# A planner's order is redrawn: landings of stores, DMA issue and early TensorE work are counted differently

## The chip, the core and the metric

The kernel runs on one core of a Trainium2 chip. The metric is the device time of one execution in microseconds (us). The engines are named as in the profile: PE (matrix products), PEld (its weight loads), DVE (VectorE), ACT (ScalarE), POOL (GpSimd) and SP (the engine whose queue issues nearly all DMAs here).

## What is computed

Two conditioned layers are applied to `x` of 4 batches x 512 tokens x 256 channels. The reference, cut to what matters (`_bitlinear` rounds its input to 8 bits by row and its weight to -1, 0, 1):

```python
# layer 0: gated recurrence, then a gated MLP; params come from cond through five bitlinears
mx = _layernorm(x) * (1 + sc_msa) + s_msa
i = _bitlinear(mx, wi, ni); f = sigmoid(_bitlinear(mx, wf, nf)); g = _bitlinear(mx, wg, ng)
o = _rmsnorm(_hgrn_scan(silu(i) * (1 - f), f), gn) * silu(g)
x = x + g_msa * _bitlinear(o, wo, no_)
x = x + g_mlp * _hgrn_mlp(_layernorm(x) * (1 + sc_mlp) + s_mlp, wm1, nm1, wm2, nm2)
# layer 1: attention of 16 heads of width 16 with a padding mask, then a GELU MLP
h = _layernorm(x) * (1 + scale_msa) + shift_msa
q, k, v = h @ qkv_w.T + qkv_b
x = x + gate_msa * (softmax(mask(q @ k.T / 4)) @ v @ proj_w.T + proj_b)
x = x + gate_mlp * (gelu((_layernorm(x) * (1 + scale_mlp) + shift_mlp) @ fc1_w.T + fc1_b) @ fc2_w.T + fc2_b)
```

## The kernel before

A prologue of some 90 us computes the conditioning and brings the weights to their ternary form. Then four batches (0 to 3) run through the same steps. Each step of each batch has a name, and the names are used below:

- **Layer 0.** `stats`, `norm_a`, `norm_b` normalise; `z_f`, `z_i`, `z_g`, `amax_*`, `scale_*`, `round_*` quantise for three products; PE turns (`zf`, `zi`, `zg`) and multiplies (`pf`, `pi`, `pg`), ACT takes the results out of PSUM (`zf_`, `pf_`, ...: a name with `_` at its end is an eviction). `d1`, `td`, `td_` are the recurrence, `o`, `sso`, `ssu`, `z_o` its norm, `w`, `pw` the output product. `m`, `G`, `Y`, `ty`, `pm` are the MLP.
- **Layer 1.** `ln2` and `xt` normalise; `k`, `q`, `v` are products. Keys and queries are split into three bf16 parts each (`k`, `kr`, `ks` and `q`, `qr`, `qs`), in two halves `c` of eight heads. Each part is stored to DRAM (`k0_out` to `k2_out`, `q0_out` to `q2_out`: lines L919 and L926, 128 KB each) and fetched back, spread over the partitions of a stack (`k0_in` to `q2_in`, line L911: three fetches for part 0, two for part 1, one for part 2, each for keys and for queries, 128 KB each). A half of a batch is thus 6 stores and 12 fetches. Only when all of a half's fetches have landed may PE form that half's scores `A` (line L1550, sixteen steps of two products each), from which DVE takes the row maxima `A_` (line L2045). The maxima go back to the stack (`nm_in`, L957); then come the scores `B` (L1576), the exponentials `B_` (ACT, L1299), `PV` (L1593) and `ot`. The rest (`a`, `pa`, `n`, `fc1`, `fc2`) is the tail.

No order is written out by hand. `plan()` runs at build time: every step has an engine, a planned duration, a `late` (what passes until another engine may use the result) and the steps it comes after. It walks through time and, on each engine that is free, takes of the steps that are ready the one with the longest way to the end. `WHEN`, the planned starts, then only sets the order: `woven` emits each engine's instructions in it. The hardware waits on semaphores, and each engine works in the order given; an instruction of SP's queue that waits holds all behind it. In the trace SP's wait for a store stands on the fetch, L911.

```python
after_of[before].append((k, step[0] != STEPS[before][0]))
...
if k not in done or done[k][STEPS[k][0] != engine] > now + 1e-6:
```

These are the two places where the plan distinguishes steps on one engine from steps on two: `done[k]` holds the end of a step and the end plus `late`, and the second is used only where the engines differ. A store and its fetch are both SP's.

Of the kernel before, what the change touches and what calls it, by code (L numbers as in the profile page):

```python
# [103 lines left out]
RANK = {"mix": (0.0,) * 4, "tail": (0.0,) * 4, "A": (0.0,) * 4, "B": (0.0,) * 4}  # L104
# [33 lines left out]
def mixer_steps(i):  # L138

    rank = RANK["mix"][i]  # L140
    sp, pool, act, pe, vec = (chain(e, i, rank) for e in ("SP", "POOL", "ACT", "PE", "DVE"))
# [12 lines left out]
        chain(e, i, rank) for e in ("POOL",) * 3 + ("DVE",) * 3 + ("PE",) * 3 + ("ACT",) * 3)  # L154
# [62 lines left out]
    gates, squares, hidden, maxes = (chain(e, i, rank) for e in ("ACT", "ACT", "DVE", "DVE"))  # L217
# [37 lines left out]
    values = chain("PE", i, rank)  # L255
# [4 lines left out]
    v_evac = chain("ACT", i, rank)  # L260
    two(v_evac, "v_", 0.6, ("xt_", 1), each=[("v",)])
    for c in range(CT):
        k_rest, q_rest, k_evac, q_evac = (chain(e, i, rank) for e in ("PE", "PE", "ACT", "DVE"))
        k_out, q_out, k_in, q_in = (chain("SP", i, rank) for _ in range(4))
        for part in range(3):
# [8 lines left out]
            q_out(f"q{part}_out", 0.37, (name, c), n=(c,), late=("DMA", 0.35, 2.2))  # L274
        last_v = [("v", 1)] if c else []
        for part in range(3):
            n = sum(p[1] == part for p in PARTS)
            k_in(f"k{part}_in", 0.6 * n, (f"k{part}_out", c), n=(c,), late=("DMA", 0.5 * n, 2.0))
            n = sum(p[0] == part for p in PARTS)
            q_in(f"q{part}_in", 0.6 * n, (f"q{part}_out", c), *last_v, n=(c,), late=("DMA", 0.5 * n, 2.0))  # L280
        chain("SP", i, rank)("rows_in", 0.9, ("xt_", 1), *last_v, n=(c,), late=("DMA", 0.1, 2.0))


def attention_steps():
# [15 lines left out]
    for i in range(BATCH):  # L300
        score_max, less_max = RANK["A"][i], RANK["B"][i]
        for k in range(NA):
            g = k // (PER // 2)
            step(pe_a, score_max, (i, "A", k), 0.42, *(stack_in(i, k // (NA // CT)) if k % (NA // CT) == 0 else []), late=0.38)
            step(dve_a, score_max, (i, "A_", k), 1.22, (i, "A", k))
            if k % (PER // 2) == PER // 2 - 1:
                step(dve_n, less_max, (i, "nm", g), 0.43, (i, "A_", k))
                step(turn, less_max, (i, "tm", g), 0.25, (i, "nm", g), late=0.2)
                two_ago = [(i, "nm_in", g - 2)] if g >= 2 else [(i - 1, "nm_in", g + 2)] if i else []
                step(act_m, less_max, (i, "tm_", g), 0.58, (i, "tm", g), *two_ago)  # L310
                step(sp, less_max, (i, "nm_in", g), 0.65, (i, "tm_", g), late=2.0)
# [1829 lines left out]
```

## Time and profile before

| what | value |
|---|---|
| time, 3 runs | 776.59 us median (774.03 to 778.68) |
| profiled execution | 776.1 us, of which the span from first to last instruction is 774.2 us |
| mean granted clock of TensorE | 0.884 |
| busy: PE, DVE, ACT, POOL | 576.1, 499.9, 412.0, 144.4 us |
| DMA | 53.95 MB, mean 70 GB/s |

Times in the rows below are in us from the span's start. A timeline row gives start, duration, engine, line, operation and tiles; at its end, in brackets, how long the engine had stood idle just before and what it waited for. Rows of SP are the issue of a DMA, not its landing. Idle time of an engine matters only where the chain of work runs through it.

### The profile page before, as it was taken

How to read it: one execution, taken by the hardware profiler on the slowest of the kernel's cores; microseconds unless marked ns; L12 is line 12 of the kernel's file. 1: busy time of each engine (PE TensorE's matmuls, PEld its weight loads, DVE VectorE, ACT ScalarE, POOL GpSimd, SP SyncE). 2: the span in 40 equal slices, each digit the busy share in tenths (PEclk: the TensorE clock that was granted, in tenths of full speed). 3: DMA queues.
4: the chain of work that ended last, by engine and by line, in shares of the span. 5: the costliest groups of instructions: out<-in, count | busy, mean ns of one | idle time of the engine just before them, and what ended most of it. 6: DMA issues, size and time to landing. Idle time of an engine off the chain costs nothing.

```text
span 774.2 us, 9495 instructions
## 1 busy us (share of the span) xinstructions
PE 576.1 (74%) x3105; PEld 320.7 (41%) x3117; DVE 499.9 (65%) x935; ACT 412.0 (53%) x783; POOL 144.4 (19%) x152
## 2 busy tenths in 40 slices
PE   0247416655578799699998579995669598998997
PEld 0246305524432243364453445852333142335476
DVE  2567478789738978588456797875986355736002
ACT  4688517555251768364776279254226366793220
POOL 1111045323520104011001442223011000002100
PEclk9999857757796999899999689998679799999999
DMA  8994330000043002420003000024111212000001
GB/s 302 418 369 157 114 127 2 1 0 1 2 136 111 2 1 80 123 77 15 0 2 126 1 0 1 1 77 148 44 35 58 68 32 93 3 2 0 0 1 55
DMA packets 26328, 53.95 MB, mean 70 GB/s; under 512 B 3856, under 2 KB 20244, under 8 KB 24360
## 3 DMA queue, kind: packets, MB, share of 16 engines
q1 hardware_dynamic: 25480, 52.53, 19.9%
q10 hardware_dynamic: 800, 0.81, 0.3%
q8 instruction: 26, 0.43, 0.2%
q14 instruction: 22, 0.18, 0.1%
HBM read 44.75 MB, written 8.45 MB: 69 GB/s over the span
## 4 chain that ended last, share of the span: by engine, by line
PE 33%; issue 27%; DVE 16%; DMA 8%; ACT 6%; POOL 3%; DVEq 3%; SPq 2%; POOLq 1%; ACTq 0%
PE ps L1466 7%; PE ps L1624 5%; PE ps L1442 4%; PE ps L1550 4%; PE ps L1455 3%; DVE negm L2045 3%; PE ps L1576 3%; DMA qparts_scratch<-arena 2%; PE ps L1593 2%; DMA kparts_scratch<-arena 2%; SPq L911 2%; PE ps L1511 2%; PE ps L1521 2%; DMA xx<-in_x 1%; DMA arena<-qparts_scratch 1%
## 5 line engine op out<-in xcount | busy, mean ns | idle before, releaser
L2045 DVE TENSOR_REDUCE negm<-ps 128x2 f32<-128x1024 f32 x128 | 153.0, 1219 | 74.7 <-PE ps L1550 74.0
L1299 ACT ACTIVATE arena<-ps 128x512 f32<-128x512 f32 x256 | 136.0, 605 | 54.0 <-PE ps L1576 53.2
L1550 PE MATMUL ps<-arena 97*128 97x512 bf16 x256 | 86.4, 432 | 44.7 <-DMA arena<-qparts_scratch 22.6
L1442 PE MATMUL ps<-ident,arena 128*128 128x128 f32 x320 | 56.2, 329 | 64.9 <-DVE arena L1870 38.3
L1576 PE MATMUL ps<-arena 99*128 99x512 bf16 x256 | 82.7, 396 | 5.7 <-DMA arena<-nmT_room 3.7
L1442 PEld LDWEIGHTS ps<-ident,arena 128*128 128x128 f32 x320 | 46.9, 172 | 78.1 <-issue 30.6
L1593 PE MATMUL ps<-arena 128*32 128x512 f32 x512 | 70.9, 623 | 0.9 <-ACT arena L1299 0.9
L1550 PEld LDWEIGHTS ps<-arena 97*128 97x128 bf16 x256 | 22.5, 102 | 95.4 <-DVE negm L2045 31.6
L1466 PE MATMUL ps<-arena,w_fc 128*128 128x512 f32 x128 | 57.6, 593 | 2.0 <-ACT arena L1185 1.1
L1624 PE MATMUL ps<-w_fc,arena 128*128 128x256 f32 x256 | 57.2, 380 | 0.7 <-ACT arena L1320 0.5
L2074 DVE TENSOR_TENSOR arena<-ps,gates 128x512 f32<-128x512 f32 x16 | 10.9, 688 | 71.2 <-PE ps L1624 57.1
L1624 PEld LDWEIGHTS ps<-w_fc,arena 128*128 128x128 f32 x256 | 48.3, 190 | 8.5 <-issue 0.9
L1576 PEld LDWEIGHTS ps<-arena 99*128 99x128 bf16 x256 | 22.7, 100 | 68.4 <-issue 33.7
L1069 POOL TENSOR_TENSOR arena<-arena,rows 128x1024 f32<-128x1024 f32 x12 | 28.3, 2364 | 66.3 <-DVE arena L2011 66.2
L1116 ACT ACTIVATE xx<-arena 128x2048 bf16<-128x2048 f32 (+4 forms) x25 | 34.4, 1375 | 11.8 <-DMA arena<-in_wa 11.8
L1159 ACT ACTIVATE arena<-arena 128x256 bf16<-128x256 f32 x48 | 19.5, 421 | 39.1 <-DVE arena L1846 38.0
L1169 ACT ACTIVATE arena<-ps 128x512 bf16<-128x512 f32 x40 | 23.0, 601 | 30.8 <-PE ps L1442 30.6
L1455 PE MATMUL ps<-tern_all,arena 128*128 128x256 bf16 x256 | 33.5, 280 | 7.8 <-issue 4.9
L1511 PE MATMUL ps<-tern_all,arena 128*128 128x512 bf16 x123 | 36.4, 425 | 3.5 <-ACT arena L1169 2.2
L1320 ACT ACTIVATE arena<-ps,cols 128x512 f32<-128x512 f32 x32 | 20.7, 695 | 28.7 <-PE ps L1466 28.5
L1466 PEld LDWEIGHTS ps<-arena,w_fc 128*128 128x128 f32 x128 | 23.7, 190 | 27.5 <-issue 25.1
L1266 ACT ACTIVATE arena<-ps,cols 128x512 bf16<-128x512 f32 x24 | 16.5, 693 | 32.6 <-PE ps L1537 20.6
(191 smaller groups left out, 991.0 us busy)
## 6 DMA issues: line engine op xcount, KB each, us to landing
arena<-in_wa SPq DMA_DIRECT2D x4, 2304.0 KB, 22.9
arena<-kparts_scratch SPq DMA_DIRECT2D x48, 128.0 KB
arena<-qparts_scratch SPq DMA_DIRECT2D x48, 128.0 KB
arena<-mod_scratch SPq DMA_DIRECT2D x8, 384.0 KB, 4.9
kparts_scratch<-arena SPq DMA_DIRECT2D x24, 128.0 KB, 2.2
qparts_scratch<-arena SPq DMA_DIRECT2D x24, 128.0 KB, 2.2
arena<-in_wm SPq DMA_DIRECT2D x1, 2048.0 KB, 10.1
xx<-in_x SPq DMA_DIRECT2D x4, 512.0 KB, 8.6
```

The lines of the kernel that those rows point to most:

```text
L1069: nc.gpsimd.tensor_tensor(sgate[s][t], y[s][:, t], rows[:, ROWS["nm2"][0]:ROWS["nm2"][1]], ALU.mult).then_inc(yn_ready[s], 1)
L1116: nc.scalar.activation(absjunk[:, c % 2, 0:e - a], flat[:, a:e], ACT.Abs, accum_out=asum[:, c:c + 1]).then_inc(abs_done, 1)
L1299: nc.scalar.activation(PR[s][:, n % 2, j, :], bank_of(i, "B", e), ACT.Exp).then_inc(bank_taken[BANK[i, "B", e]], 1)
L1442: last = nc.tensor.transpose(bank_of(i, name, c)[:, t * P:(t + 1) * P], src[:, t, c * P:(c + 1) * P], ident[:])
L1455: last = nc.tensor.matmul(bank_of(i, name, a)[:, (t % 2) * DIM:(t % 2 + 1) * DIM], xT[:, k, t * P:(t + 1) * P], w[:, k, :], start=k == 0, ...
L1466: last = nc.tensor.matmul(bank_of(i, name, n), w[:, k, n * P:(n + 1) * P], xT[:, k, :], start=k == 0, stop=k == CT - 1)
L1511: last = nc.tensor.matmul(bank_of(i, name, t, h), xq[s][:, 0, c, t * P:(t + 1) * P], tern["wm1"][:, c, at + h * 512:at + (h + 1) * 512], s ...
L1550: last = nc.tensor.matmul(banks_of(i, "A", k)[:, n % 2], QS[s][0:A_ROWS, h, t * P:(t + 1) * P], KS[s][0:A_ROWS, h, :], start=True, stop=True)
L1576: nc.tensor.matmul(bank_of(i, "B", e), KS[s][0:B_ROWS, h, kt * P:(kt + 1) * P], QS[s][0:B_ROWS, h, :], start=True, stop=True).then_inc(ban ...
L1593: last = nc.tensor.matmul(bank_of(i, "O", g)[32 * j:32 * j + 32], V[s][:, kt, g * HPG + j, :], PR[s][:, n % 2, j, :], start=kt == 0, stop= ...
L1624: last = nc.tensor.matmul(bank_of(i, "fc2", a)[:, (t % 2) * DIM:(t % 2 + 1) * DIM], gelu[s][:, k, t * P:(t + 1) * P], w_fc2[:, k, :], star ...
L2045: nc.vector.tensor_reduce(negm[:, s * HG + g, t, j:j + 2], banks_of(i, "A", k), AX.X, ALU.max, negate=True).then_inc(bank_taken[BANK[i, "A ...
```

## The change

Six edits to the plan's numbers, and a few semaphores.

- A step on SP that comes after another step on SP now waits, in the plan, for that step's landing, and the step's length of way counts it.
- Planned issue of a store goes from 0.37 to 0.6 us, and the tail of its landing from 2.2 to 1.1 us; of a fetch from 2.0 to 1.8 us; small changes at `rows_in`, `out`.
- The plan takes PE's steps 1.3 times as long until 130 us.
- `pf_` (Tanh) no longer counts as a function of the exponential's table, and a planned table load is 1.5 us instead of 1.3.
- `RANK` is given by section instead of by stage; all its values are still 0. `ready()` keeps its answer for speed.
- The stacks' arrivals have a semaphore for each slot (batch modulo 2) and half instead of one for each half. Small loads of the prologue share `ld_small`, two stored-flags become `rows_stored`, and two flags become `setup_done`.

```diff
-TABLE = {"B_": EXP, "pf_": EXP, "pi_": SILU, "pg_": SILU, "G_": SILU, "fc1_": GELU}
+TABLE = {"B_": EXP, "pi_": SILU, "pg_": SILU, "G_": SILU, "fc1_": GELU}
-TABLE_LOAD = 1.3
+TABLE_LOAD = 1.5
+ISSUE = 0.6
+SLOW_UNTIL, SLOW = 130.0, 1.3
...
-            k_out(f"k{part}_out", 0.37, (name, c), n=(c,), late=("DMA", 0.35, 2.2))
+            k_out(f"k{part}_out", ISSUE, (name, c), n=(c,), late=("DMA", 0.35, 1.1))
...
-            k_in(f"k{part}_in", 0.6 * n, (f"k{part}_out", c), n=(c,), late=("DMA", 0.5 * n, 2.0))
+            k_in(f"k{part}_in", ISSUE * n, (f"k{part}_out", c), n=(c,), late=("DMA", 0.5 * n, 1.8))
...
-    sp("out", 0.4, ("add4",), late=5.0)
+    sp("out", 0.43, ("add4",), late=7.5)
...
-            after_of[before].append((k, step[0] != STEPS[before][0]))
+            after_of[before].append((k, step[0] != STEPS[before][0] or step[0] == "SP"))
...
+                at = max(at, done[k][STEPS[k][0] != engine or engine == "SP"])
...
+            if engine == "PE" and now < SLOW_UNTIL:
+                took *= SLOW
...
-    stacks_in = [sem(f"stacks_in_{c}") for c in range(CT)]
+    stacks_in = [[sem(f"stacks_in_{s}_{c}") for c in range(CT)] for s in range(2)]
...
-                        pe.wait_ge(stacks_in[k // (NA // CT)], (i + 1) * STACKS)
+                        pe.wait_ge(stacks_in[i % 2][k // (NA // CT)], (i // 2 + 1) * STACKS)
...
-        vec.wait_ge(ld_mask, 16)
+        vec.wait_ge(ld_small, 64)
```

What moves is the order on each engine. Line numbers in the changed kernel are larger by 13 to 15: L919 becomes L934, L926 becomes L941, L911 becomes L926, L1550 becomes L1565.

SP's queue at the first half of batch 0's stack (its stores L919 and L926, its fetches L911), before:

```order
L919 DMA kparts_scratch<-arena 128x512
L911 DMA arena<-kparts_scratch 16x4096 x3
L926 DMA qparts_scratch<-arena 128x512
L911 DMA arena<-qparts_scratch 16x4096 x3
L919 DMA kparts_scratch<-arena 128x512
L926 DMA qparts_scratch<-arena 128x512
L911 DMA arena<-kparts_scratch 16x4096 x2
L911 DMA arena<-qparts_scratch 16x4096 x2
L919 DMA kparts_scratch<-arena 128x512
L926 DMA qparts_scratch<-arena 128x512
L911 DMA arena<-kparts_scratch 16x4096
L911 DMA arena<-qparts_scratch 16x4096
```

The same place in the changed kernel (stores L934 and L941, fetches L926):

```order
L934 DMA kparts_scratch<-arena 128x512
L941 DMA qparts_scratch<-arena 128x512
L926 DMA arena<-kparts_scratch 16x4096 x3
L926 DMA arena<-qparts_scratch 16x4096 x3
L934 DMA kparts_scratch<-arena 128x512
L941 DMA qparts_scratch<-arena 128x512
L934 DMA kparts_scratch<-arena 128x512
L941 DMA qparts_scratch<-arena 128x512
L934 DMA kparts_scratch<-arena 128x512
L941 DMA qparts_scratch<-arena 128x512
L926 DMA arena<-kparts_scratch 16x4096 x2
L926 DMA arena<-qparts_scratch 16x4096 x2
```

Stores now run ahead in groups: both first stores ahead of the first fetches, then four stores of this half and the first two of the other half ahead of the next fetches (the last two single fetches follow). Batch 1 has the same order, and batch 2 one much like it.

SP's queue at the first half of batch 3's stack, before:

```order
L919 DMA kparts_scratch<-arena 128x512
L911 DMA arena<-kparts_scratch 16x4096 x3
L926 DMA qparts_scratch<-arena 128x512
L911 DMA arena<-qparts_scratch 16x4096 x3
L926 DMA qparts_scratch<-arena 128x512
L911 DMA arena<-qparts_scratch 16x4096 x2
L919 DMA kparts_scratch<-arena 128x512
L911 DMA arena<-kparts_scratch 16x4096 x2
L926 DMA qparts_scratch<-arena 128x512
L911 DMA arena<-qparts_scratch 16x4096
L919 DMA kparts_scratch<-arena 128x512
L911 DMA arena<-kparts_scratch 16x4096
```

The same place in the changed kernel:

```order
L934 DMA kparts_scratch<-arena 128x512
L926 DMA arena<-kparts_scratch 16x4096 x3
L941 DMA qparts_scratch<-arena 128x512
L926 DMA arena<-qparts_scratch 16x4096 x3
L934 DMA kparts_scratch<-arena 128x512
L941 DMA qparts_scratch<-arena 128x512 x2
L934 DMA kparts_scratch<-arena 128x512
L926 DMA arena<-kparts_scratch 16x4096 x2
L926 DMA arena<-qparts_scratch 16x4096 x2
L926 DMA arena<-kparts_scratch 16x4096
L926 DMA arena<-qparts_scratch 16x4096
```

Before, each store has its own fetches right behind it, six times; now this is so for the first two, and the other four stores go out together.

ACT's queue where batches 0 and 1 meet in layer 0 (`sso0`, `ssu0` are batch 0's `sso` and `ssu`; rows with `dscale1` are batch 1's `pf_`, `pi_`, `pg_`; L1195 is its `tf_`; of the x3 row the first two are batch 0's `w_`), before:

```order
L1220 ACTIVATE arena,sso0<-ps 128x256 x4
L1169 ACTIVATE arena<-ps 128x512
L1159 ACTIVATE arena,ssu0<-arena 128x256 x4
L1169 ACTIVATE arena<-ps 128x512
L1205 ACTIVATE arena<-arena,qscale1 128x256 x4
L1169 ACTIVATE arena<-ps 128x512 x3
L1178 ACTIVATE arena<-ps,dscale1 128x256 x2
L1169 ACTIVATE arena<-ps 128x512 x2
L1178 ACTIVATE arena<-ps,dscale1 128x256 x2
L1169 ACTIVATE arena<-ps 128x512
L1178 ACTIVATE arena<-ps,dscale1 128x256 x4
L1195 ACTIVATE arena<-ps 128x512 x2
```

The same place in the changed kernel (L1169 is L1184, L1178 is L1193, L1195 is L1210; batch 0's `w_` is the last row):

```order
L1235 ACTIVATE arena,sso0<-ps 128x256 x4
L1184 ACTIVATE arena<-ps 128x512
L1193 ACTIVATE arena<-ps,dscale1 128x256 x2
L1174 ACTIVATE arena,ssu0<-arena 128x256 x4
L1184 ACTIVATE arena<-ps 128x512 x2
L1193 ACTIVATE arena<-ps,dscale1 128x256 x2
L1184 ACTIVATE arena<-ps 128x512
L1193 ACTIVATE arena<-ps,dscale1 128x256 x4
L1210 ACTIVATE arena<-ps 128x512 x2
L1193 ACTIVATE arena<-ps,dscale1 128x256 x4
L1184 ACTIVATE arena<-ps 128x512 x2
```

Batch 1's evictions up to `pg_` now stand ahead of batch 0's `w_`. On DVE, likewise, batch 1's `amax_g` now stands ahead of batch 0's `d1`, and its `scale_i` to `dscale_ig` ahead of batch 0's `o_`.

## Rows read from the trace of the kernel before

**Rows 1.** The page's chain that ended last, shares of the span by line

```profile
PE ps L1466 7%; PE ps L1624 5%; PE ps L1442 4%; PE ps L1550 4%; PE ps L1455 3%; DVE negm L2045 3%; PE ps L1576 3%; DMA qparts_scratch<-arena 2%; PE ps L1593 2%; DMA kparts_scratch<-arena 2%; SPq L911 2%; PE ps L1511 2%; PE ps L1521 2%; DMA xx<-in_x 1%; DMA arena<-qparts_scratch 1%
```

**Rows 2.** Waits of PE for DMAs at L1550: us in total, times, longest

```profile
PE ps L1550 <- DMA arena<-qparts_scratch: 22.6, 4, 6.5
PE ps L1550 <- DMA arena<-kparts_scratch: 7.7, 1, 7.7
```

**Rows 3.** Waits of SP's queue for stores at L911: us in total, times, longest

```profile
SPq L911 <- DMA kparts_scratch<-arena: 34.2, 23, 4.2
SPq L911 <- DMA qparts_scratch<-arena: 15.2, 9, 2.1
```

**Rows 4.** Timeline of SP, batch 0, first half: start, us, issue

```profile
213.55 0.32 SPq L919 DMA_DIRECT2D kparts_scratch<-arena  x1
215.25 1.82 SPq L911 DMA_DIRECT2D arena<-kparts_scratch  x3
217.12 0.58 SPq L926 DMA_DIRECT2D qparts_scratch<-arena  x1
219.45 1.75 SPq L911 DMA_DIRECT2D arena<-qparts_scratch  x3
...
225.89 0.95 SPq L919 DMA_DIRECT2D kparts_scratch<-arena  x1
...
228.82 0.49 SPq L911 DMA_DIRECT2D arena<-kparts_scratch  x1
229.35 0.59 SPq L911 DMA_DIRECT2D arena<-qparts_scratch  x1
```

**Rows 5.** Timeline, the five places where PE waits for a stack

```profile
231.88 1.04 PE L1550 MATMUL ps<-arena 97*128 97x512 bf16 x2 [4.87 <-DMA arena<-qparts_scratch]
232.96 1.23 DVE L2045 TENSOR_REDUCE negm<-ps 128x2 f32<-128x1024 f32 x1 [5.49 <-PE ps L1550]
...
324.76 1.03 PE L1550 MATMUL ps<-arena 97*128 97x512 bf16 x2 [5.96 <-DMA arena<-qparts_scratch]
325.84 1.22 DVE L2045 TENSOR_REDUCE negm<-ps 128x2 f32<-128x1024 f32 x1 [6.16 <-PE ps L1550]
...
532.22 1.04 PE L1550 MATMUL ps<-arena 97*128 97x512 bf16 x2 [6.52 <-DMA arena<-qparts_scratch]
533.29 1.23 DVE L2045 TENSOR_REDUCE negm<-ps 128x2 f32<-128x1024 f32 x1 [6.90 <-PE ps L1550]
...
571.18 1.89 PE L1550 MATMUL ps<-arena 97*128 97x512 bf16 x4 [5.23 <-DMA arena<-qparts_scratch]
572.25 2.35 DVE L2045 TENSOR_REDUCE negm<-ps 128x2 f32<-128x1024 f32 x2 [2.05 <-PE ps L1550]
...
612.96 1.03 PE L1550 MATMUL ps<-arena 97*128 97x512 bf16 x2 [7.72 <-DMA arena<-kparts_scratch]
614.04 1.23 DVE L2045 TENSOR_REDUCE negm<-ps 128x2 f32<-128x1024 f32 x1 [7.97 <-PE ps L1550]
```

**Rows 6.** Timeline of SP, the first stores of batches 1, 2 and 3

```profile
303.52 0.32 SPq L919 DMA_DIRECT2D kparts_scratch<-arena  x1
...
511.79 0.33 SPq L919 DMA_DIRECT2D kparts_scratch<-arena  x1
...
590.75 0.33 SPq L919 DMA_DIRECT2D kparts_scratch<-arena  x1
```

**Rows 7.** Timeline of layer 0, batches 0 and 1

```profile
118.70 1.67 DVE L1846 SCALAR_TENSOR_TENSOR arena<-arena,rstd 128x256 f32<-128x256 f32 x4
...
125.02 2.22 DVE L1938 SCALAR_TENSOR_TENSOR arena<-arena 128x1024 f32<-128x1024 f32 x1
...
127.16 1.21 DVE L1853 TENSOR_REDUCE amax<-arena 128x4 f32<-128x1024 f32 x1
...
142.04 1.54 ACT L1169 ACTIVATE arena<-ps 128x512 bf16<-128x512 f32 x3
...
154.21 2.33 DVE L1943 TENSOR_TENSOR_SCAN arena<-arena,ps 128x512 f32<-128x512 f32 x2 [1.28 <-PE ps L1442]
```

More of the change, by code:

```diff
@@ L103 @@
 STRETCH = 2.0
-RANK = {"mix": (0.0,) * 4, "tail": (0.0,) * 4, "A": (0.0,) * 4, "B": (0.0,) * 4}
+SECTIONS = {
+    "in": "x_in mods_in stats rstd0 norm_a norm_b ssx rms0 z_f z_i z_g amax_f amax_i amax_g scale_f scale_i scale_g round_f round_i round_g dscale_f dscale_ig "
[7 rows of a table added]
+}
+SECTION = {name: section for section, names in SECTIONS.items() for name in names.split()}
+RANK = {section: (0.0,) * BATCH for section in SECTIONS}
 DRAINED = frozenset(("z_f", "scale_f", "scale_i", "d1", "z_o", "scales1", "dscale1", "add1", "norm1a", "norm1b", "z_m", "scales2", "dscale2", "scales3", "dscale3", "add2"))
@@ L116, in times, with chain @@
     return took, late
-def chain(engine, i, rank):
+def chain(engine, i):
     steps = []
@@ L125, in step @@
         key = (i, name, *n)
-        STEPS[key] = (engine, *times(engine, name, took, late), [k if isinstance(k[0], int) else (i, *k) for k in after], rank)
+        STEPS[key] = (engine, *times(engine, name, took, late), [k if isinstance(k[0], int) else (i, *k) for k in after])
         steps.append(key)
@@ L138, in mixer_steps @@
 def mixer_steps(i):
-    rank = RANK["mix"][i]
-    sp, pool, act, pe, vec = (chain(e, i, rank) for e in ("SP", "POOL", "ACT", "PE", "DVE"))
+    sp, pool, act, pe, vec = (chain(e, i) for e in ("SP", "POOL", "ACT", "PE", "DVE"))
     s2 = i - 2
@@ L153, in mixer_steps @@
     rms, pool_i, pool_g, vec_f, vec_i, vec_g, pe_f, pe_i, pe_g, act_f, act_i, act_g = (
-        chain(e, i, rank) for e in ("POOL",) * 3 + ("DVE",) * 3 + ("PE",) * 3 + ("ACT",) * 3)
+        chain(e, i) for e in ("POOL",) * 3 + ("DVE",) * 3 + ("PE",) * 3 + ("ACT",) * 3)
     rms("rms0", 1.76, ("ssx",))
@@ L216, in mixer_steps @@
     two(act, "m_", 0.6, each=[("m",)])
-    gates, squares, hidden, maxes = (chain(e, i, rank) for e in ("ACT", "ACT", "DVE", "DVE"))
+    gates, squares, hidden, maxes = (chain(e, i) for e in ("ACT", "ACT", "DVE", "DVE"))
     for t in range(TT):
@@ L254, in mixer_steps @@
     two(act, "xt_", 0.78, each=[("xt",)])
[L255 removed]
+    values = chain("PE", i)
     for c in range(CT):
@@ L259, in mixer_steps @@
     two(values, "v", 1.7, ("xt_", 1), **wide)
-    v_evac = chain("ACT", i, rank)
+    v_evac = chain("ACT", i)
     two(v_evac, "v_", 0.6, ("xt_", 1), each=[("v",)])
     for c in range(CT):
-        k_rest, q_rest, k_evac, q_evac = (chain(e, i, rank) for e in ("PE", "PE", "ACT", "DVE"))
-        k_out, q_out, k_in, q_in = (chain("SP", i, rank) for _ in range(4))
+        k_rest, q_rest, k_evac, q_evac = (chain(e, i) for e in ("PE", "PE", "ACT", "DVE"))
+        k_out, q_out, k_in, q_in = (chain("SP", i) for _ in range(4))
         for part in range(3):
@@ L290, in attention_steps, with step @@
     engine_of = {id(x): e for e, x in zip(engines, lists)}
-    def step(to, rank, key, took, *after, late=0.0):
+    def step(to, key, took, *after, late=0.0):
         engine = engine_of[id(to)]
-        STEPS[key] = (engine, *times(engine, key[1], took, late), list(after), rank)
+        STEPS[key] = (engine, *times(engine, key[1], took, late), list(after))
         to.append(key)
@@ L374, in plan @@
     left = sum(len(steps) for _, steps in CHAINS)
+    head = [steps[0] for _, steps in CHAINS]
     now, events = 0.0, [0.0]
@@ L400, in plan, with ready @@
                 ends.append(k)
-    for key, step in STEPS.items():
-        level[key] += step[4]
-    def ready(engine, key):
-        for k in STEPS[key][3]:
-            if k not in done or done[k][STEPS[k][0] != engine] > now + 1e-6:
-                return False
-        return True
+    for key in STEPS:
+        level[key] += RANK[SECTION[key[1]]][key[0]]
+    ready_at = [None] * len(CHAINS)
+    def ready(c, engine, key):
+        if ready_at[c] is None:
+            at = 0.0
+            for k in STEPS[key][3]:
+                if k not in done:
+                    return False
+                at = max(at, done[k][STEPS[k][0] != engine or engine == "SP"])
+            ready_at[c] = at
+        return ready_at[c] <= now + 1e-6
     def unit_of(key):
@@ L431, in plan @@
             for c in of_engine[engine]:
[L432 removed]
+                key = head[c]
+                if key is None or best and best[0] <= -level[key] or not ready(c, engine, key):
                     continue
[L434 removed]
                 name, rank = key[1], -level[key]
[L436 to L437 removed]
                 if engine == "PE" and unit_of(key):
```

86 lines of the change are left out of this document (38 added, 48 removed), and 7 rows, old and new, of the table SECTIONS.

## The prediction, made before the changed kernel ran

> **What bounds the kernel now.** I read the page's chain first [rows 1]: the chain that ended last. PE's lines lead it, but transfers stand in it too. The stores of the stack's parts (`kparts_scratch`, `qparts_scratch`) have 2% each, SP's own issue at L911 another 2%, a fetch 1%. These shares sum to 7%, some 54 us of 774, of which a different order on SP can touch a part.
>
> Then the waits. PE waits for the stacks' DMAs at L1550 for 22.6 + 7.7 = 30.3 us, in five places [rows 2]. SP's own queue stands still at L911 for stores to land: 34.2 + 15.2 = 49.4 us in 23 + 9 = 32 times, 1.54 us on average [rows 3]. That is the link: a fetch stands right behind its own store, waits there until the store has landed, and holds back the next store meanwhile.
>
> The timeline of SP shows one such stage whole [rows 4]. The first store goes out at 213.55 and its fetch at 215.25: 1.70 us for one landing. Only then can the next store go (217.12), its fetch waits until 219.45, and so on four times, until the last fetch goes at 229.35. PE's first `A` starts at 231.88, 2.53 us later [rows 5]. From the first store to the first `A` are 18.33 us in batch 0, and in the others (first stores [rows 6], first `A` [rows 5]) 21.24, 20.43 and 22.21 us.
>
> Last, whether a shorter stage would shorten the whole. At the five places DVE starts `A_` after 5.49, 6.16, 6.90, 2.05 and 7.97 us of idleness [rows 5], as it waits for PE; so in four of them both engines that carry the scores stand still, and time saved there passes on. In the fourth (batch 2, second half) DVE idles only 2.05 of PE's 5.23 us, so no more than that is to be won.
>
> **The change, part by part.**
>
> *Batch 0, first half.* The queue before has four waits for landings; the new order has one, since both first stores are out before the first fetch, and the other four before the next fetches. Three landings at 1.54 us are 4.6 us. Against it, two stores of the other half now stand ahead of the last fetches: 2 x 0.6 us, by the issue of 0.58 in [rows 4]. I take -3.4 us. Bounds: 0 and DVE's idle time, -5.49.
>
> *Batch 1, first half.* Its stage is the slow one: fetches stand behind five landings there, and the new order leaves one, so up to 4 x 1.54 - 1.2 = 5.0 us. But a store that waits for its part's eviction now holds six fetches behind it rather than two or three, and DVE and ACT set when the parts are there. I take half, -2.5; bounds 0 and -6.16.
>
> *Batch 2, first half.* Five waits become one with one foreign store ahead: 4 x 1.54 - 0.6 = 5.6. The second parts of `q` are evicted by DVE ahead of the scores' maxima now, which helps the stores. I take -4.5, bounds 0 and -6.90.
>
> *Batch 2, second half.* -2.05, what DVE idles; bounds 0 and that.
>
> *Batch 3, first half.* Six pairs of store and fetch become two pairs and one group of four stores, so six waits become two: 4 x 1.54 = 6.2 us, which passes on in full, since both engines stand still there for nearly 8 us. I take -6.2; bounds -3 (half of it, if the last part's eviction sets the time) and -7.97.
>
> *Layer 0, batches 0 and 1.* This is the edit that speaks against the change. Longer planned PE work shifts the order where the two batches overlap. Batch 0's `d1` (125.02) now comes after batch 1's `amax_g`, which ended at 127.16 + 1.21 = 128.37 [rows 7]: 128.37 - 125.02 = 3.4 us later. Its `w_` (within the ACT row at 142.04) now stands behind batch 1's evictions up to `pg_`. What is queued behind them is all of batch 0's MLP and its stack, thus the first `A` of the kernel. I take +3.4. Below, the cost may be a gain of 3 us (the work of batch 1 done earlier is not lost, it is missing later). Above, all of batch 1's front could stand ahead, from its `norm_b` (118.70 + 1.67 = 120.37) to the end of its scan (154.21 + 2.33 = 156.54): 36.2 us. I take the low price, since most of batch 1's front ran between batch 0's steps already, and what moves ahead now is a few rows an engine.
>
> *The rest* I cost at nothing: small loads that share `ld_small`, `rows_stored` and `setup_done` lie in the prologue behind longer loads and weight work; a semaphore for each slot of a stack only makes PE's wait exact; the order keeps its number of table loads. Should the prologue's cover be gone, a late small load costs one landing, 1.5 us.
>
> **Sum.** -3.4 - 2.5 - 4.5 - 2.05 - 6.2 + 3.4 = -15.25 us. Against the profiled execution, 776.1, this gives 760.9; that execution lies 0.5 us under the median of the runs (776.59), so 761.3 there, and I write 761. For the likeliest case the single bounds, not all at once, give 751 to 768.
>
> **A rule against it.** Stores in a group share the rings with the fetches ahead of them. In [rows 4] a store issued at 225.89, right behind four fetches, let its own fetch go at 228.82: 2.93 us against 1.70 for the store that went alone, 1.23 more. The Trainium skill ("DMA: Bandwidth & Descriptors", section "Queues, rings and completion order") says that each DMA engine takes descriptors in ring order, and that a semaphore's increment lands only after every earlier write of that DMA engine. By that rule a store behind six fetches would report later than they do, and grouping would give back part of what it saves; the trace agrees in direction, with the 1.23 us above.
>
> **Rivals.**
> - *Half-paid (B).* The landings that remain grow by 1.23 us each. With two of them on the way of each of four stages (the wait that remains, and the last landing before `A`), 8 x 1.23 = 9.8 us return: 776.1 - 15.25 + 9.8 = 770.7, 771 as a median. For it speaks the row above; against it, that the last fetches stand behind fewer transfers than six.
> - *The waits only move (C).* The stack is complete earlier, but the parts' evictions by ACT and DVE set when it is, or PE reaches `A` earlier and waits as long. For it: the stores of batch 1 and batch 3 go out one by one over 15 us and more, partly because `k1`, `k2` are evicted late. Against it: SP stands still 49.4 us in landings alone. Time: about 775.
> - *Slower by layer 0 (D).* Batch 1's rows stand ahead of batch 0's on three engines, and batch 0's first stack comes late by more than the stacks gain. The gains without the front are 18.65 us. It decides from the point at which the first store of batch 0 goes more than 18.65 + 3.9 = 22.5 us later than 213.55, thus after 236. At the middle of the dearer half, 29.5 us, the time is 776.1 - 18.65 + 29.5 = 787. For it: three engines get batch 1's rows first. Against it: PE and DVE are filled with the other batch's work in the meantime, and the row that moves on DVE is 1.21 us long.
>
> **How the numbers follow.** Chances: the forecast 0.52, B 0.22, C 0.14, D 0.12. About 0.5%, 3.9 us, is what a measurement of this kernel can tell from no change, so faster means under 772.7. The forecast and four fifths of B are faster: 0.70. C and the rest of B are the same: 0.18. D is slower: 0.12. The range of 751 to 776 holds nearly all of the forecast, B, and most of C; D and the ends stay out, some 0.2. The likeliest case's own range is 751 to 768.
>
> **What the changed profile would show.** SP's waits for stores at the fetch (now L926) fall from 49.4 to about 20 us, in some 15 times instead of 32. PE's waits for the stacks (now L1565) fall from 30.3 to 15 us or less. From the first store to the first `A`, batch 3 takes some 16 us instead of 22.21, batch 2 some 16 instead of 20.43. The first store of batch 0 goes at about 217. If it goes after 236, D holds; if SP's waits fall and PE's do not, C; if the stores' mean landing rises towards 3 us, B. The prediction is wrong in its sign if the front of layer 0 costs more than the stacks give, and wrong in its size above all if a late store holds up the six fetches behind it: then SP's waits show at the stores' lines (L934, L941), for ACT or DVE, instead of at L926.

## The result, and the profile after

| | before | changed |
|---|---|---|
| time, 4 runs each | 776.74 us (774.03 to 778.68) | 744.77 us (743.41 to 746.71) |
| ratio | | 0.9593, 95% interval 0.9555 to 0.963 |
| span of the profiled execution | 774.2 us | 743.6 us |
| mean granted clock of TensorE | 0.884 | 0.899 |

The kernel is 32 us faster. The forecast was 761 with a range of 751 to 776: the sign was right and the size less than half of what came, below the range.

The page's busy times and its chain (shares of the span by engine, then by line):

```profile
PE 568.8 (76%) x3105; PEld 314.8 (42%) x3117; DVE 501.5 (67%) x935; ACT 411.4 (55%) x783; POOL 141.4 (19%) x152
...
PE 39%; issue 25%; DVE 20%; ACT 6%; DVEq 4%; POOL 3%; DMA 1%; ACTq 1%; POOLq 0%; SPq 0%
PE ps L1481 10%; PE ps L1639 6%; DVE negm L2058 5%; PE ps L1470 4%; PE ps L1457 3%; PE ps L1608 3%; PE ps L1565 3%; PE ps L1591 3%; PE ps L1526 2%; DVE xx L1863 2%; DVE bst L1835 1%; DVE arena L1897 1%; DVE arena L1859 1%; DVEq L1870 1%; DMA xx<-in_x 1%
```

The stores, the fetches and SP's issue, 7% of the chain in [rows 1], are gone from it. What is left of DMA is `x`'s first load.

SP's waits in the changed kernel (us in total, times, longest): L926 is the fetch, L941 and L934 are the stores of `q` and `k`:

```profile
SPq L941 <- DVE arena L2048: 40.0, 10, 16.1
...
SPq L934 <- ACT arena L1281: 20.0, 8, 4.1
...
SPq L926 <- DMA kparts_scratch<-arena: 7.1, 4, 2.5
...
SPq L926 <- DMA qparts_scratch<-arena: 1.6, 2, 1.4
```

Waits for stores to land at the fetch fell from 49.4 us in 32 times [rows 3] to 8.7 us in 6. A second half's fetch of `q` has its wait for the store on another line, L939 before and L954 now: 8.6 us in 5 times there, 4.8 in 4 now. What SP still waits for at the stores is DVE and ACT making the parts; before, these two waits were 29.3 and 19.9 us.

PE's waits in the changed kernel (the same columns): the first row is a layer 0 turn that waits for DVE's rounding, the second a stack.

```profile
PE ps L1457 <- DVE arena L1883: 52.3, 4, 25.0
...
PE ps L1565 <- DMA arena<-qparts_scratch: 1.6, 2, 1.0
```

The wait for stacks, 30.3 us in [rows 2], is down to 1.6 us. The first stage on SP's timeline (start, us, issue):

```profile
217.32 0.32 SPq L934 DMA_DIRECT2D kparts_scratch<-arena  x1
219.18 0.32 SPq L941 DMA_DIRECT2D qparts_scratch<-arena  x1
219.54 1.82 SPq L926 DMA_DIRECT2D arena<-kparts_scratch  x3
221.41 1.86 SPq L926 DMA_DIRECT2D arena<-qparts_scratch  x3
223.31 0.58 SPq L934 DMA_DIRECT2D kparts_scratch<-arena  x1
...
226.70 0.44 SPq L941 DMA_DIRECT2D qparts_scratch<-arena  x1
227.19 1.12 SPq L926 DMA_DIRECT2D arena<-kparts_scratch  x2
...
230.25 0.59 SPq L926 DMA_DIRECT2D arena<-qparts_scratch  x1
```

Against [rows 4] there is no gap left between 219.18 and 230.84, only issue. On PE's timeline the first `A` then stands at 233.11, and PE has worked until just before:

```profile
228.03 4.48 PE L1526 MATMUL ps<-tern_all,arena 128*128 128x512 bf16 x20
233.11 1.04 PE L1565 MATMUL ps<-arena 97*128 97x512 bf16 x4 [0.60 <-DMA arena<-qparts_scratch]
```

Where the 30.6 us of span went can be counted whole from the view of busy times by stretch (stretch, length, busy PE, PEld, DVE, ACT, POOL, granted clock, DMA), cut at batch 0's first store. Before:

```profile
0.00:213.55 213.55, 97.30 (x795) 78.09 (x797) 145.67 (x367) 119.33 (x215) 59.36 (x75) 0.80 0.36 135
213.55:774.20 560.65, 478.78 (x2312) 242.58 (x2321) 354.25 (x568) 292.64 (x568) 85.06 (x77) 0.92 0.15 45
```

Changed:

```profile
0.00:217.32 217.32, 95.72 (x800) 75.98 (x803) 145.75 (x368) 120.70 (x217) 55.39 (x75) 0.82 0.35 133
217.32:743.60 526.28, 473.10 (x2307) 238.85 (x2315) 355.77 (x567) 290.66 (x566) 85.97 (x77) 0.93 0.15 48
```

PE's idle time (length less busy) in the front grew from 116.3 to 121.6 us, +5.4. Behind it, it fell from 81.9 to 53.2 us, -28.7, which is just what the waits for stacks lost (30.3 to 1.6); the other waits there changed one by one (3.7 us for the fetch of the maxima went, those for DVE's maxima grew by about as much), but not in sum. PE's busy time over the whole fell from 576.1 to 568.8, -7.3, with as many products (3105). The sum: 5.4 - 28.7 - 7.3 = -30.6.

### The profile page after: what moved, and what is told of

The parts are those of the page before. It is cut to its first block, busy times and chain, and to the rows that moved or that the text cites. A ratio compares the mean times of both kernels' runs of the same rounds, so it can differ in the third digit from the quotient of the medians.

```text
span 743.6 us, 9495 instructions
## 1 busy us (share of the span) xinstructions
PE 568.8 (76%) x3105; PEld 314.8 (42%) x3117; DVE 501.5 (67%) x935; ACT 411.4 (55%) x783; POOL 141.4 (19%) x152
## 4 chain that ended last, share of the span: by engine, by line
PE 39%; issue 25%; DVE 20%; ACT 6%; DVEq 4%; POOL 3%; DMA 1%; ACTq 1%; POOLq 0%; SPq 0%
PE ps L1481 10%; PE ps L1639 6%; DVE negm L2058 5%; PE ps L1470 4%; PE ps L1457 3%; PE ps L1608 3%; PE ps L1565 3%; PE ps L1591 3%; PE ps L1526 2%; DVE xx L1863 2%; DVE bst L1835 1%; DVE arena L1897 1%; DVE arena L1859 1%; DVEq L1870 1%; DMA xx<-in_x 1%
## 5 line engine op out<-in xcount | busy, mean ns | idle before, releaser
L1457 PE MATMUL ps<-ident,arena 128*128 128x128 f32 x320 | 52.7, 315 | 70.7 <-DVE arena L1883 52.3
L1565 PE MATMUL ps<-arena 97*128 97x512 bf16 x256 | 84.0, 421 | 18.8 <-DVE negm L2058 15.0
L1457 PEld LDWEIGHTS ps<-ident,arena 128*128 128x128 f32 x320 | 43.9, 164 | 84.0 <-issue 29.9
L1608 PE MATMUL ps<-arena 128*32 128x512 f32 x512 | 69.3, 611 | 0.8 <-ACT arena L1314 0.4
L1565 PEld LDWEIGHTS ps<-arena 97*128 97x128 bf16 x256 | 21.4, 100 | 72.4 <-DVE negm L2058 37.5
L1184 ACT ACTIVATE arena<-ps 128x512 bf16<-128x512 f32 x40 | 23.1, 610 | 49.9 <-PE ps L1457 49.8
L1526 PE MATMUL ps<-tern_all,arena 128*128 128x512 bf16 x123 | 33.7, 413 | 2.4 <-ACT arena L1184 1.1
L1481 PE MATMUL ps<-arena,w_qkv 128*128 128x512 f32 x64 | 33.1, 648 | 1.5 <-ACT arena L1200 1.5
```

The lines of the kernel that those rows point to most:

```text
L1457: last = nc.tensor.transpose(bank_of(i, name, c)[:, t * P:(t + 1) * P], src[:, t, c * P:(c + 1) * P], ident[:])
L1481: last = nc.tensor.matmul(bank_of(i, name, n), w[:, k, n * P:(n + 1) * P], xT[:, k, :], start=k == 0, stop=k == CT - 1)
L1526: last = nc.tensor.matmul(bank_of(i, name, t, h), xq[s][:, 0, c, t * P:(t + 1) * P], tern["wm1"][:, c, at + h * 512:at + (h + 1) * 512], s ...
L1565: last = nc.tensor.matmul(banks_of(i, "A", k)[:, n % 2], QS[s][0:A_ROWS, h, t * P:(t + 1) * P], KS[s][0:A_ROWS, h, :], start=True, stop=True)
L1608: last = nc.tensor.matmul(bank_of(i, "O", g)[32 * j:32 * j + 32], V[s][:, kt, g * HPG + j, :], PR[s][:, n % 2, j, :], start=kt == 0, stop= ...
```

## The experiments

All ratios are to the kernel before, run beside each. "Plan of before" means all of its numbers and rules; all experiments carry the changed kernel's semaphores.

| run | what it has | time, us | ratio, 95% interval |
|---|---|---|---|
| e4 | plan of before, new semaphores | 776.51 | 0.9987 (0.9957 to 1.0017) |
| e1 | SP's stack order new, the rest of before | 759.56 | 0.9761 (0.9732 to 0.9789) |
| e15 | the same in first halves alone | 750.75 | 0.9674 (0.965 to 0.9699) |
| e13 | as e1 but for batch 3's second half | 753.22 | 0.9712 (0.9688 to 0.9736) |
| e14 | e13, batch 2's late `q` parts moved ahead | 748.98 | 0.9649 (0.9627 to 0.967) |
| e5 | e1, the same parts moved ahead | 753.94 | 0.9737 (0.9697 to 0.9776) |
| e9 | e1, one fetch of maxima moved ahead | 758.38 | 0.9762 (0.9732 to 0.9792) |
| e2 | other engines new, SP of before | 767.75 | 0.9862 (0.9831 to 0.9893) |
| e3 | landings alone | 746.7 | 0.9599 (0.9578 to 0.962) |
| e6 | landings waited for, not counted in the way | 738.99 | 0.9529 (0.9498 to 0.956) |
| e10 | landings, issue numbers | 736.52 | 0.9476 (0.9448 to 0.9504) |
| e11 | e10, not counted in the way | 739.04 | 0.9512 (0.9479 to 0.9545) |
| e12 | landings, issue numbers, tables | 738.78 | 0.95 (0.9462 to 0.9538) |
| e8 | all but tables | 734.34 | 0.9467 (0.9439 to 0.9494) |
| e16 | e8, not counted in the way | 740.75 | 0.955 (0.9527 to 0.9572) |
| e7 | tables alone | 781.71 | 1.0088 (1.0058 to 1.0118) |
| changed | all edits | 744.77 | 0.9593 (0.9555 to 0.963) |

**SP's queue or the other engines?** In the first experiment the plan runs twice, and only the stack's steps on SP take the new order:

```diff
-plan()
+NEW = True
+plan()
+SP_NEW = dict(WHEN)
+NEW = False
+plan()
+for i in range(BATCH):
+    for c in range(CT):
+        keys = [(i, f"{x}{part}_{way}", c) for x in "kq" for part in range(3) for way in ("out", "in")]
+        WHEN.update(zip(sorted(keys, key=SP_NEW.get), sorted(WHEN[key] for key in keys)))
```

> The plan of before, on all engines, with one thing changed: within each half of each batch, the 6 stores and 12 fetches of the stack stand in SP's queue in the changed kernel's order, at the places that these steps had before. Theory S (SP's order alone makes the gain, 32 us in all): 745 to 752 us. Theory C (the order on PE, DVE and ACT, which puts other work where PE waited, makes at least half of it): 758 to 772 us, with PE's waits for stacks smaller than the 30.3 us of before but not gone, some 10 to 20 us.

759.56 us, and 11.2 us of waits for stacks: theory C, though SP's order alone gives a little over half, 18 of the 32 us. Two stands of 8 us are left, as PE's timeline shows:

```profile
554.78 1.89 PE L1574 MATMUL ps<-arena 97*128 97x512 bf16 x4 [7.97 <-DMA arena<-qparts_scratch]
...
631.04 0.61 PE L1600 MATMUL ps<-arena 99*128 99x512 bf16 x1 [8.52 <-DMA arena<-nmT_room]
```

The first is batch 2's second half, longer than the 5.23 us of [rows 5]. In the second, batch 3's scores `B` wait for the fetch of their maxima; before, PE stood 2.85 us there.

The reverse experiment keeps SP's order of before, and takes all else from the new plan:

```diff
+SP_ORDER = {key: at for key, at in WHEN.items() if STEPS[key][0] == "SP"}
...
+WHEN.update(SP_ORDER)
```

> The changed kernel on PE, DVE, ACT and POOL, but SP's queue in the order of before: each fetch right behind its store. Theory S: 770 to 780 us, the whole gain lost. Theory C: 750 to 765 us, with SP's waits for landings back near 45 us, but PE with other work meanwhile.

767.75 us, 10 us of gain: between the two ranges, 2.75 us above theory C's and 2.25 below theory S's. The whole gain is not lost, as S had it (the ratio's interval ends at 0.9893), but less is kept than C said. SP waits for landings as much as ever, and PE half as long for stacks (SP's waits, then PE's):

```profile
SPq L932 <- DMA kparts_scratch<-arena: 36.3, 23, 4.2
...
SPq L932 <- DMA qparts_scratch<-arena: 14.8, 10, 2.0
```

```profile
PE ps L1571 <- DMA arena<-qparts_scratch: 12.1, 4, 4.3
PE ps L1571 <- DMA arena<-kparts_scratch: 3.3, 1, 3.3
```

51.1 us on SP, as before, but 15.4 instead of 30.3 us on PE. So the second effect, the order on PE, DVE and ACT, is real: parts come earlier, or PE has other work while it would stand.

**Which stages?** Where do the halves of SP's new order differ? One experiment takes it in the first half of each batch alone (`for c in range(1)` in the loop above).

> SP's new order in the first half of each batch alone, which are the four stages that the prediction priced at 3.4, 2.5, 4.5 and 6.2 us, 16.6 us in all; second halves and all other engines as before. If these prices hold: a ratio of 0.976 to 0.982. If a stage gives its whole stand of PE (25 us without the second half of batch 2): 0.964 to 0.970.

0.9674, about 25 us: the second case. This is the cleanest run for the prediction's stage terms, since all engines but SP keep their order. SP's first stores of the four batches, and PE's timeline at the first `A` of each and at batch 2's second half:

```profile
213.05 0.33 SPq L943 DMA_DIRECT2D kparts_scratch<-arena  x1
...
298.21 0.33 SPq L943 DMA_DIRECT2D kparts_scratch<-arena  x1
...
499.60 0.33 SPq L943 DMA_DIRECT2D kparts_scratch<-arena  x1
...
568.87 0.33 SPq L943 DMA_DIRECT2D kparts_scratch<-arena  x1
```

```profile
228.21 0.61 PE L1574 MATMUL ps<-arena 97*128 97x512 bf16 x2 [1.70 <-DMA arena<-qparts_scratch]
...
314.10 0.61 PE L1574 MATMUL ps<-arena 97*128 97x512 bf16 x2 [0.61 <-DMA arena<-qparts_scratch]
...
515.54 0.60 PE L1574 MATMUL ps<-arena 97*128 97x512 bf16 x2 [2.03 <-DMA arena<-qparts_scratch]
...
550.33 1.04 PE L1574 MATMUL ps<-arena 97*128 97x512 bf16 x4 [3.22 <-DMA arena<-qparts_scratch]
...
585.11 0.61 PE L1574 MATMUL ps<-arena 97*128 97x512 bf16 x2 [1.76 <-DMA arena<-qparts_scratch]
```

From first store to first `A`: 15.16, 15.89, 15.94 and 16.24 us, against 18.33, 21.24, 20.43 and 22.21. Shorter by 3.17, 5.35, 4.49 and 5.97, together 18.98 us. But the span fell by 774.2 - 747.2 = 27.0 us. The rest is in the same rows. The pair of `A` products behind the stand takes 0.60 or 0.61 us here and 1.03 or 1.04 us in [rows 5]: PE had gone to its lower clock (1.2 instead of 2.4 GHz) while it stood. By the sums of the busy times PE works 569.94 us here, 576.08 before:

```profile
sum 747.20, PE 569.94 PEld 317.57 DVE 498.97 ACT 411.92 POOL 144.32; mean PE 284.97 PEld 158.79 DVE 249.48 ACT 205.96 POOL 72.16
```

The waits for stacks are down by 21.0 (30.3 to 9.3), the products by 6.1: 27.1 of the 27.0 us. This execution was the fastest of e15's four (749.12 us); by the medians the gain is 25 us. The granted clock shows the products' part at the first stand (stretch, length, busy PE, PEld, DVE, ACT, POOL, clock, DMA): 0.73 while PE stood and 0.50 behind it before, 1.00 behind the short stand in e15:

```profile
227.00:231.88 4.88, 0.02 (x1) 0.00 (x1) 0.47 (x1) 2.13 (x4) 2.23 (x1) 0.73 0.49 156
231.88:236.00 4.12, 3.90 (x9) 1.50 (x11) 2.03 (x3) 0.00 (x0) 0.00 (x0) 0.50 0.56 156
...
228.21:232.00 3.79, 3.79 (x16) 1.34 (x16) 3.14 (x4) 1.51 (x4) 0.52 (x1) 1.00 0.45 142
```

**The two stands of 8 us.** Three moves test what they are.

```diff
+WHEN[2, "qr_", 1] = WHEN[2, "A_", 0] + 1e-3
+WHEN[2, "qs", 1] = WHEN[2, "A", 2] + 1e-3
+WHEN[2, "qs_", 1] = WHEN[2, "A_", 3] + 1e-3
```

> The stack-order kernel (759.56 us; PE still stands 7.97 us for the second half of batch 2's stack) with three steps of that half moved ahead: on DVE the evictions of the second and third part of q from behind the maxima A_ 11 and A_ 13 to behind A_ 0 and A_ 3, and on PE the third part's product from behind A 13 to behind A 2. Theory Q (these late evictions are what the order on the other engines mended): the 7.97 us stand gone or under 1.5 us, time 750 to 754 us. Rival D (DVE is the bound there, and maxima that come later cost as much): 757 to 762 us.

The stand of 7.97 us is gone, but the gain is not clear. The time, 753.94 us, lies in theory Q's range, yet the kernel before was faster beside this run too (774.30 us against 777.89), and the ratios are 0.9737 against 0.9761, intervals that overlap.

```diff
+WHEN[3, "nm_in", 0] = WHEN[3, "q0_out", 1] - 1e-3
```

> The stack-order kernel (759.56 us) with one step of SP's queue moved: the fetch of batch 3's first maxima (nm_in) stands ahead of the second half's last three stores and fetches instead of behind most of them. There PE stood 8.52 us at its scores B for this fetch. Theory N (in the stack-order kernel, what the shorter stage of batch 3 gave was taken back by this fetch, which waits in the queue behind landings): PE's wait under 1.5 us, time 750 to 754 us. Rival (the wait moves on to the second half's stack, whose fetches come later): 757 to 761 us.

The rival holds. The fetch comes in time, and PE stands next for the stack of the same half, of which the fetches now come later:

```profile
624.32 0.39 PE L1601 MATMUL ps<-arena 99*128 99x512 bf16 x1 [0.63 <-DMA arena<-nmT_room]
...
634.75 1.03 PE L1575 MATMUL ps<-arena 97*128 97x512 bf16 x2 [8.29 <-DMA arena<-qparts_scratch]
```

So it is the half as a whole that was late in SP's queue. The next run gives that half its old order back (`for c in range(CT if i < BATCH - 1 else 1)`).

> The stack-order kernel (ratio 0.976), but the second half of batch 3's stack keeps the order of before in SP's queue. Theory M (there the new order did not match the other engines' order: the stores of q stood behind those of k, whose evictions come late, so PE stood 8.5 us for what was queued behind them): PE's wait there under 2 us, ratio 0.963 to 0.969. Rival (the time is set elsewhere, and the wait moves on once more): 0.973 to 0.980.

0.9712, between the two cases: that wait falls from 8.52 to 2.83 us, as long as it was before, and the time by some 4 us (the two intervals just touch). So in this half the new SP order, put on evictions that come in the order of before, seems to cost time. With batch 2's parts of `q` moved ahead as well:

> The same, and the late parts of q in batch 2's second half moved ahead as in the kernel that did this alone (0.974). Theory M with Q: 0.955 to 0.964, near the 0.9593 of the change with PE, DVE and ACT in the order of before but for three steps. Rival D (DVE is the bound in batch 2): no better than the kernel without this move, within 0.003 of it.

0.9649, 0.0063 or 4.9 us below the kernel without this move, just outside of the range for M with Q. D falls: those three steps are worth something here, where the run of e5 alone did not show it. They are not worth the whole stand, though, which was 8.88 us in e13. DVE had been idle for 5.71 us of it, by its timeline in e13:

```profile
557.53 2.35 DVE L2067 TENSOR_REDUCE negm<-ps 128x2 f32<-128x1024 f32 x2 [5.71 <-PE ps L1574]
```

So this stand was worth about what DVE idled in it, not its length. PE's waits for DMAs that are left in e14:

```profile
PE ps L1577 <- DMA arena<-qparts_scratch: 4.5, 4, 1.8
PE ps L1603 <- DMA arena<-nmT_room: 4.3, 2, 2.9
```

**The edits to the plan one by one.** The semaphores alone:

> The plan of before in everything, with the changed kernel's semaphores (a semaphore for each slot of the stacks, shared flags of the prologue). Both theories: 773 to 779 us, no difference from before. If the semaphores release PE earlier or the prologue's start moves, 765 to 771 us.

No difference. The landings alone (all other numbers of before):

> Of the six edits to the plan's numbers only the first: a step on SP behind a step on SP waits in the plan for the landing, and its way counts it. Numbers of issue, of slow PE work and of tables are those of before. If this edit is the cause of the gain: 742 to 752 us. If the other numbers carry half of it: 755 to 768 us.

0.9599, what the whole change gives. The landing is counted in two places, and the next run undoes the one that lengthens the way:

```diff
-            after_of[before].append((k, step[0] != STEPS[before][0] or step[0] == "SP"))
+            after_of[before].append((k, step[0] != STEPS[before][0]))
```

> Only half of the first edit: the plan's steps wait for a landing, but a step's way to the end does not count it, and all other numbers are those of before. The order of the stack's stores and fetches becomes grouped, yet the second part of q in batch 2's second half is evicted behind most maxima, as before. Theory Q: a stand of PE of 5 to 9 us remains at that place, time 752 to 760 us. If waiting for landings in the plan is all that counts: 744 to 749 us, as with the whole edit.

0.9529: faster than with both, and out of both ranges. PE waits for stacks once, 3.4 us, in the first half of batch 2, and not at the place that theory Q named.

> Only the first two edits to the plan: landings counted, and the new planned issue and tails of stores and fetches. Tables and early PE work as before. Landings alone gave a ratio of 0.960, all edits but that of the tables 0.947. If the issue numbers make that difference: 0.944 to 0.950 (732 to 737 us). If the slow early PE work makes it: 0.955 to 0.962 (741 to 748 us).

0.9476, so the new issue numbers are worth another 1.2%.

> As the kernel with the first two edits, but a step's way to the end does not count the landing; the plan only waits for it. Without the new issue numbers this half of the first edit gave a ratio of 0.953, against 0.960 with the whole. If counting the landing in the way does no good by itself: 0.940 to 0.952 (729 to 740 us). If the earlier result was the chance of one order: 0.955 or more.

0.9512, in the first range, but not faster than the kernel with it (0.9476): the intervals overlap, yet all four runs (737.96 to 739.82 us) lie above all four of that kernel beside them (735.59 to 737.45). The same step undone in the fastest kernel:

> The changed kernel without the tables' edit and without counting the landing in a step's way (the plan only waits for it). The kernel without the tables' edit gave 0.9467. If counting it does no good: 0.940 to 0.947, the fastest so far. If it does: 0.950 to 0.956.

0.955, worse than the 0.9467 of the kernel with it. With this half of the edit undone the time is lower by some 5 us in one setting, higher by 2.5 in another and by 6 in a third. So it seems to work through the order that happens to come out.

The tables, whose edit alone puts batch 1's `amax_g` ahead of batch 0's `d1`:

> The plan of before with the edit of the tables alone; it is this one that puts batch 1's front ahead of batch 0's d1 and w_. Theory F (the front costs what the prediction priced, 3.4 us, and it stays): first store of batch 0 3 to 5 us later, time 779 to 782 us. Rival G (it costs that at the first store, and gives it back later, since batch 1's work is done by then): first store 3 to 5 us later, time 773 to 778 us.

781.71 us, 0.9% slower. Its first store and its `d1`, on SP's and DVE's timelines:

```profile
215.48 0.33 SPq L934 DMA_DIRECT2D kparts_scratch<-arena  x1
```

```profile
127.44 2.48 DVE L1951 SCALAR_TENSOR_TENSOR arena<-arena 128x1024 f32<-128x1024 f32 x1
```

`d1` is 2.4 us later than in [rows 7] and the store 1.9 us, less than both theories said. The time lies in F's range, but not for F's reason: by the ratio the loss is 6.8 us, twice the price of 3.4 (the kernel before ran at 774.30 us beside it). More is lost further on than at the first store. PE's first `A` of batch 2 starts 8.0 us later than in [rows 5], and the span is 5.2 us longer:

```profile
540.19 1.03 PE L1565 MATMUL ps<-arena 97*128 97x512 bf16 x2 [5.74 <-DMA arena<-qparts_scratch]
```

> The changed kernel with the edit of the tables undone. Theory F: first store of batch 0 back at about 213.5, time 739 to 742 us, faster than the changed kernel's 744.77. Rival G: 744 to 748 us.

734.34 us, the fastest of all, 10 us under the changed kernel and below F's range. But its first store goes at 216.58, not at 213.5, so most of this isn't made at the front. In e10, which lacks the longer early PE work as well, the store goes at 213.95: it is that edit which moves the store here, and the time is no longer for it (734.34 against 736.52 us).

> The changed kernel with PE's early steps at their old planned length: landings, issue numbers and the tables' edit. Theory T (the tables' edit costs 7 to 10 us wherever it stands, since batch 1's front goes ahead of batch 0's): a ratio of 0.953 to 0.965, and 7 us or more above the kernel with the first two edits alone. Rival (its cost hangs on the rest of the order): within 3 us of that kernel.

738.78 us, only 2 us above the kernel without the tables' edit (736.52), with intervals that overlap: the rival. Between these kernels the tables' edit costs from 2 us (not clear of none) to 10, by what else is in the plan. Alone it costs 0.9%, and with the longer early PE work it costs most.

## Why the prediction was wrong

**The bound was read rightly.** PE stood for stacks, because SP's queue stood for landings, and that is what the change took away.

**The stages.** By e15, which changes just them, batch 0's first half gave 3.17 us (priced 3.4), batch 2's 4.49 (4.5), batch 3's 5.97 (6.2). Batch 1's gave 5.35, and 2.5 was written: the halving for stores that wait for their evictions was a guess, and the full count of landings, 5.0, was right. That term of the sum failed, by 2.85 us; the two steps below failed by more.

**The term that the sum lacked.** The stand was priced as time only. After each of the five, PE's products ran at its lower clock: 1.03 or 1.04 us for the pair in four of the five rows of [rows 5], 1.89 for two pairs in the fifth, and 0.60 or 0.61 us a pair at four of the five places in e15 (1.04 for two pairs at the fifth). The change gave back 7.3 us of PE's busy time, and the sum had nothing for it. The Trainium skill ("TensorE: Matmul & The Clock Gate", section "Part 1: The HAM clock gate (the "warmup" mystery)") says that a gate passes a share of the clock's pulses according to how busy PE has been; the trace agrees in kind, with these rows. How much of the 7.3 us belongs to the stands is shown only in part. The rows of the products `A` and of PE's turns (busy time, mean ns of one, idle time before), before and changed, then `A` in e15:

```profile
L1550 PE MATMUL ps<-arena 97*128 97x512 bf16 x256 | 86.4, 432 | 44.7 <-DMA arena<-qparts_scratch 22.6
L1442 PE MATMUL ps<-ident,arena 128*128 128x128 f32 x320 | 56.2, 329 | 64.9 <-DVE arena L1870 38.3
...
L1565 PE MATMUL ps<-arena 97*128 97x512 bf16 x256 | 84.0, 421 | 18.8 <-DVE negm L2058 15.0
L1457 PE MATMUL ps<-ident,arena 128*128 128x128 f32 x320 | 52.7, 315 | 70.7 <-DVE arena L1883 52.3
...
L1574 PE MATMUL ps<-arena 97*128 97x512 bf16 x256 | 82.0, 413 | 24.9 <-DVE negm L2067 13.8 <-DMA arena<-qparts_scratch 9.3 <-ACT arena L1290 0.9
```

The products `A` themselves gave back 4.4 us in e15 and 2.4 in the changed kernel, where the turns gave back more, 3.5. In e3, within 2 us of the changed kernel, `A` takes 82.3 us, but PE's busy time as a whole did not fall (577.1 us, with 12 more product records in the trace).

**What is left of the stands.** I took 18.65 us off for the stacks, out of 30.3. The changed kernel took off 28.7. Of the missing 10.0, SP's order in the first halves gave 2.4 (21.0 in e15), and 7.7 lie between e15 and the changed kernel (9.3 to 1.6 us of waits), which differ in SP's second halves and in the order on PE, DVE and ACT. SP's second halves by themselves do not bring it: e1, which has them, is slower than e15 (0.9761 against 0.9674) and waits 11.2 us. To the order on the other engines the sum gave no gain, only the front's cost, and by e2 it halves PE's waits by itself. This step failed by most, 7.7 us: stands that the sum left standing went once the other engines' order changed too. For batch 2's second half I took DVE's idle 2.05 us. As a rule this is borne out by e14, where a stand was worth about DVE's idle part of it. In the changed kernel PE's wait there is 1.01 us, and what that gave was not measured by itself.

**The front.** Priced 3.4 us, and batch 0's `d1` starts at 129.04 instead of 125.02, its first store at 217.32 instead of 213.55: 4.0 and 3.8 us. On DVE's timeline of the changed kernel it stands where the order puts it, behind the row that waits for POOL:

```profile
127.90 1.22 DVE L1866 TENSOR_REDUCE amax<-arena 128x4 f32<-128x1024 f32 x1 [2.81 <-POOL arena L1059]
129.04 2.21 DVE L1951 SCALAR_TENSOR_TENSOR arena<-arena 128x1024 f32<-128x1024 f32 x1
```

The prediction laid this move of `d1` to the longer planned PE work; the tables' edit alone makes it (e7). And this row does not set the first store alone: in e8 `d1` starts at 124.99, as early as before, and the store still goes at 216.58, while in e7, with `d1` late, it goes at 215.48. The two edits move the store by 2.6 us (e10 to e8) and 1.9 (before to e7). So the size at the store was right in the changed kernel partly by luck. Nor is a later first store a cost as such, as e8 shows; the tables' edit costs 2 to 10 us over the whole time.

**Together.** -15.25 was -18.65 + 3.4. Measured it is -28.7 for the stacks, -7.3 for PE's busy time and +5.4 of PE's idle time in the front, -30.6. In the front PE also has 1.6 us less of busy time, with five product records more there (800 against 795) at a granted clock of 0.82 instead of 0.80; so the front is 3.8 us longer. The 15.35 us between forecast and measurement are thus 2.4 in SP's first halves, 7.7 in stands that the other orders removed and 7.3 in busy time, less 2.0 in the front.

**The rivals.** B fell: stores land in a median of 2.1 and 2.0 us against 2.2 and 2.2 before, by the page's DMA issues, and SP's waits are 8.7 us in 6 times, 1.45 each. The longer landings behind fetches that B built on are there, but only in single stores. In the changed kernel's first stage the store that goes alone at 217.32, then the one at 223.31 behind six fetches:

```profile
DMA to landing us min/median/max: 1.7/1.7/1.7
...
DMA to landing us min/median/max: 3.7/3.7/3.7
```

The rule on the rings thus agrees in direction. It cost nothing there, since SP had other stores to issue until 227.19. C did not hold for the changed kernel, but in e1 and e9 waits did move, to the fetch of the maxima and on to the last half's stack. D fell as a whole, though its sign is right for one edit: the tables' edit is slower alone, but with the first store only 1.9 us later.

**The signs.** I said that SP's waits would fall to about 20 us (8.7 came), PE's to 15 or less (1.6), the first store to go at about 217 (217.32). I named late stores at L934 and L941 as the thing that could spoil the size. SP's wait for DVE at the store of `q` did grow, from 29.3 to 40.0 us, and PE's wait for stacks shows no cost of it (1.6 us).

**What stays open.** Which orders on the other engines are worth the last 4 to 6 us between e14 or e15 and the changed kernel, and the further 10 us of e8, was not taken apart. That the tables' edit costs so differently from plan to plan is shown, why is not.

## What to carry to other kernels

When a stand of PE goes away, count it whole where the engine behind it stands too, and otherwise only what that engine idles (e14); then add what the products behind it lose: compare the mean of the same product behind the stand and elsewhere in the trace. A queue that works in order should send its stores in a group and fetch afterwards, but its order has to match the order in which the other engines make the parts, or it only moves the wait. When a planner's numbers change, take each edit by itself: here one edit alone gave as much as all six, and another cost up to 10 us of it unseen.

## What the runs showed of the hardware

The lower clock came with stands of a few us. Behind PE's idle times of 4.87, 5.96, 6.52 and 7.72 us [rows 5] the pair of products took 1.03 or 1.04 us; behind 0.61, 1.70, 1.76 and 2.03 us (e15) it took 0.60 or 0.61. The first pair does not tell all: after e15's 1.76 us the granted clock was 0.56 over the 3.89 us that followed. And stores in a group behind six fetches landed later than one alone (3.7 and 1.7 us, above), yet in time for SP not to wait: in the changed kernel the store of 223.31 has its fetch at 227.19, right behind the issue ahead of it, 3.9 us later; a store behind four fetches had taken up to 2.93 us [rows 4].
